# Seven small tables by matmul instead of six, and one block of other work per tile, in a recommendation tower

## The diff under test

Table 22 (1,250 rows) moves from the gathers to the lookups: 19 gathers and seven lookups a tile. The two groups of lookups (five tables, two tables) get a PSUM bank each, and a lookup waits only for the sums of its own group of the tile ahead; VectorE adds both groups' parts between the two halves. For the bank, `acc_second` becomes one bank, filled by eight steps, with two `acc_first` banks of four steps: a round, four a tile. TensorE does the four rounds of a tile without a break, then all the rest. The last dense product writes 33 rows (32 of no use) instead of one. `top2` is loaded later, into space that the setup leaves, and the semaphores `folded` and `gram_ready` are split by tile of the turn.

```diff
-TABLES8, TABLES10 = (9, 12, 16, 17, 23), (25,)
+TABLES8, TABLES10 = (9, 12, 16, 17, 23), (22, 25)
...
+LAST_STRIP = STRIP // 2 + 1
...
-        acc_second = [ctx.enter_context(nc.psum_tensor(f"acc_second{i}", [P, 512], F32)) for i in range(2)]
+        acc_second = ctx.enter_context(nc.psum_tensor("acc_second", [P, 512], F32))
...
-        acc_look = ctx.enter_context(nc.psum_tensor("acc_look", [P, 512], F32))
+        acc_look = [ctx.enter_context(nc.psum_tensor(f"acc_look{i}", [P, 512], F32)) for i in range(2)]
...
-        SUMS_BY = ((0, 9, 4), (9, 18, 5), (18, FIELDS, 6))
-        EARLY_LOOK8, EARLY_LOOK10 = 6, 2
+        SUMS_BY = ((0, 5, (0, 1)), (5, 10, (2, 3)), (10, 16, (4,)), (16, 22, (5,)), (22, FIELDS, (6,)))
+        EARLY_LOOK8 = 1
...
                 for h in range(2):
                     if look and h == 1:
-                        add_parts(i, q, 1, (q + 1) % 2, int(not late_look))
+                        for group in range(2):
+                            add_parts(i, q, 1, (q + 1) % 2, group)
...
-                wait_for(pe, look_added, through(i, q, 2, 2 * more + group))
+                wait_for(pe, look_added, through(i, q, 2, 2 * more + group - 1))
...
-                        ins = nc.tensor.matmul(acc[0:1, cols], top3[:, k:k + 1], hid2[:, k, cols],
+                        ins = nc.tensor.matmul(acc[0:LAST_STRIP, cols],
+                                               vecs[:, VEC_TOP3 + k:VEC_TOP3 + k + LAST_STRIP], hid2[:, k, cols],
                                                start=(k == 0), stop=(k == RES2 - 1))
...
             def tile(i, q, look=True):
-                for n in range(BANKS_PER_TILE):
-                    triple_banks(i, BANKS_PER_TILE * q + n)
-                    if n == SUMS_AFTER:
-                        sum_cross(i, q - 1)
-                        if look:
-                            look_up(i, q, 2, 0)
-                        sum_pairs(i, q - 1)
-                    if n == MIDDLE_AFTER:
-                        for r in MIDDLE_RESULTS:
-                            mlp_result(i, q - 1, r)
-                for r in LAST_RESULTS:
-                    mlp_result(i, q - 1, r)
+                for m in range(ROUNDS_PER_TILE):
+                    triple_round(i, ROUNDS_PER_TILE * q + m)
+                if look:
+                    look_up(i, q, 2, 0)
+                sum_cross(i, q - 1)
                 if look:
                     look_up(i, q, 2, 1)
-                for lo, hi, r in SUMS_BY:
+                sum_pairs(i, q - 1)
+                for lo, hi, results in SUMS_BY:
                     sum_triples(i, q, lo, hi)
-                    mlp_result(i, q - 1, r)
+                    for r in results:
+                        mlp_result(i, q - 1, r)
```

More of the change, by code:

```diff
@@ L23 @@
 BANK_STEPS = 4
-BANKS_PER_HALF = HALF // BANK_STEPS
-BANKS_PER_TILE = 2 * BANKS_PER_HALF
-BANKS_PER_BLOCK = TILES_PER_BLOCK * BANKS_PER_TILE
+ROUND_STEPS = 2 * BANK_STEPS
+ROUNDS_PER_HALF = HALF // ROUND_STEPS
+ROUNDS_PER_TILE = 2 * ROUNDS_PER_HALF
+DONE = 3
+DONE_PER_TILE = DONE * ROUNDS_PER_TILE
+DONE_PER_BLOCK = TILES_PER_BLOCK * DONE_PER_TILE
 ROWS8, ROWS10 = 1000, 1250
-TABLES8, TABLES10 = (9, 12, 16, 17, 23), (25,)
+TABLES8, TABLES10 = (9, 12, 16, 17, 23), (22, 25)
 ORDER = tuple(f for f in range(FIELDS) if f not in TABLES8 + TABLES10) + TABLES8 + TABLES10
@@ L126, in build, with onehots_in @@
         diag = [sb(f"diag{i}", [P, HALF, FIELDS1, G])[:, :, :, :] for i in range(2)]
-        def onehots_in(flat, at):
-            eight = flat[0:SMALL_PARTS, at:at + SMALL_BLOCKS8 * P // 2].bitcast(BF16).rearrange(
+        WORDS8, WORDS10 = SMALL_BLOCKS8 * P // 2, SMALL_BLOCKS10 * P // 2
+        def onehots_in(flat8, at8, flat10, at10):
+            eight = flat8[0:SMALL_PARTS, at8:at8 + WORDS8].bitcast(BF16).rearrange(
                 "p (a f n) -> p a f n", a=PER8, n=P)
-            at += SMALL_BLOCKS8 * P // 2
-            ten = flat[0:SMALL_PARTS, at:at + SMALL_BLOCKS10 * P // 2].bitcast(BF16).rearrange(
+            ten = flat10[0:SMALL_PARTS, at10:at10 + WORDS10].bitcast(BF16).rearrange(
                 "p (a f n) -> p a f n", a=PER10, n=P)
@@ L139, in build @@
         trip2 = sb("trip2", [P, KEPT, BLOCK])
-        first_onehots = onehots_in(trip1[:, :, :].rearrange("p j n -> p (j n)"), 0)
-        second_onehots = onehots_in(pairs[1].rearrange("p t c -> p (t c)"), 0)
-        later_onehots = onehots_in(sums_flat, 0)
+        late = sb("late", [P, max(FIELDS1 * FIRST, 9 * BLOCK)])
+        flat = trip1[:, :, :].rearrange("p j n -> p (j n)")
+        first_onehots = onehots_in(flat, 0, flat, WORDS8)
+        second_onehots = onehots_in(pairs[1].rearrange("p t c -> p (t c)"), 0, late, 0)
+        later_onehots = onehots_in(sums_flat, 0, sums_flat, WORDS8)
         small_parts = sb("small_parts", [SMALL_PARTS, SMALL_CHUNKS, SPLITS, EMB], BF16)
@@ L167, in build @@
         top1 = sb("top1", [P, 2, TOP1])
-        top2 = sb("top2", [P, TOP1 // P, TOP2])
-        vecs = sb("vecs", [P, VECTORS])
+        at = WORDS8 + WORDS10
+        top2 = sums_flat[:, at:at + TOP1 // P * TOP2].rearrange("p (m n) -> p m n", n=TOP2)
+        vecs = sb("vecs", [P, VECTORS + LAST_STRIP])
         bias = sb("bias", [P, 1])
@@ L174, in build @@
         zero_one = sb("zero_one", [P, 2])
-        late = sb("late", [P, max(FIELDS1 * FIRST, 9 * BLOCK)])
         z = late[:, 0:2 * BLOCK].rearrange("p (m n) -> p m n", n=BLOCK)
@@ L199, in build @@
         acc_first = [ctx.enter_context(nc.psum_tensor(f"acc_first{i}", [P, 512], F32)) for i in range(2)]
-        acc_second = [ctx.enter_context(nc.psum_tensor(f"acc_second{i}", [P, 512], F32)) for i in range(2)]
+        acc_second = ctx.enter_context(nc.psum_tensor("acc_second", [P, 512], F32))
         acc_z = ctx.enter_context(nc.psum_tensor("acc_z", [P, 512], F32))
-        acc_look = ctx.enter_context(nc.psum_tensor("acc_look", [P, 512], F32))
+        acc_look = [ctx.enter_context(nc.psum_tensor(f"acc_look{i}", [P, 512], F32)) for i in range(2)]
         acc_mlp = [ctx.enter_context(nc.psum_tensor(f"acc_mlp{i}", [P, 512], F32)) for i in range(2)]
-        ring = [acc_z, acc_look] + acc_mlp
+        ring = [acc_z, acc_look[0]] + acc_mlp
         ids_loaded = sem("ids_loaded")
@@ L213, in build @@
         small_loaded = sem("small_loaded")
+        top2_loaded = sem("top2_loaded")
         identity_ready = sem("identity_ready")
@@ L244, in build @@
         look_added = sem("look_added")
-        gram_ready = sem("gram_ready")
-        folded = sem("folded")
+        gram_ready = [sem(f"gram_ready{i}") for i in range(TILES_PER_BLOCK)]
+        folded = [sem(f"folded{i}") for i in range(TILES_PER_BLOCK)]
         z_done = sem("z_done")
@@ L251, in build @@
         y_stored = sem("y_stored")
-        end_pairs, end_wide = acc_look, acc_mlp + acc_first
-        end_narrow, end_y = (acc_second[0], acc_second[1]), acc_look
+        end_pairs, end_wide = acc_look[0], acc_mlp + acc_first
+        end_narrow, end_y = (acc_second, acc_look[1]), acc_look[0]
         end = slice(BLOCK - P, BLOCK)
@@ L274, in build @@
         JOBS = WIDE2_FROM + len(wide2_jobs)
-        SUMS_AFTER = 1
         FIRST_RESULTS = 4
-        EARLY_AFTER = {1: 4, 3: 5, 5: 6}
-        MIDDLE_AFTER, MIDDLE_RESULTS = 4, (0, 1)
-        LAST_RESULTS = (2, 3)
-        SUMS_BY = ((0, 9, 4), (9, 18, 5), (18, FIELDS, 6))
-        EARLY_LOOK8, EARLY_LOOK10 = 6, 2
-        IDS_AFTER = 3
+        EARLY_AFTER = {0: 4, 1: 5, 2: 6}
+        SUMS_BY = ((0, 5, (0, 1)), (5, 10, (2, 3)), (10, 16, (4,)), (16, 22, (5,)), (22, FIELDS, (6,)))
+        EARLY_LOOK8 = 1
+        IDS_AFTER = 2
         ONEHOTS = PER8 + PER10
@@ L292, in build @@
         RESULTS = RES1 + RES2 + 1
-        SMALL_LOADS = 3
+        SMALL_LOADS = 2
         LOOK_EARLY = (14, 17)
@@ L315, in through, with own_through @@
             return i * (TILES_PER_BLOCK * each) + (q * each + more)
+        def own_through(i, q, each):
+            return i * each + (q // TILES_PER_BLOCK + 1) * each
         def columns(q):
@@ L347, in _ @@
             sp.dma_start(w1_rows, w1.rearrange("i l m -> i (l m)")).then_inc(w1_loaded, 16)
-            sp.dma_start(vecs[:, :], vectors).then_inc(vecs_loaded, 16)
+            sp.dma_start(vecs[:, 0:VECTORS], vectors).then_inc(vecs_loaded, 16)
             sp.dma_start(dense_rows, dense).then_inc(dense_loaded, 16)
@@ L357, in _ @@
                 small_loaded, 16)
-            sp.dma_start(top2[:, :, :], w_top2.rearrange("(m p) n -> p m n", p=P)).then_inc(small_loaded, 16)
             for k in (1, 2):
@@ L381, in _ @@
                 cols = columns(t)
-                sp.wait_ge(triples_copied, 2 * BANKS_PER_TILE * (t + 1))
+                sp.wait_ge(triples_copied, DONE_PER_TILE * (t + 1))
                 sp.dma_start(trip2[SECOND:FULL, 0:UNFOLDED, cols],
-                             trip2[0:CROSS, UNFOLDED:NC, cols]).then_inc(folded, 16)
```

(150 more changed lines are left out.)

## The program it belongs to

```python
e = stack([tbl_f[ids[:, f]] for f in range(26)], axis=1)     # (2048, 26, 32)
x1 = einsum('bik,bjk,hij->bhk', e, e, W1) + b1
x2 = einsum('bik,bjk,hij->bhk', x1, e, W2) + b2
z = sum(concatenate([x1, x2], axis=1), axis=-1)              # (2048, 256)
h = concatenate([z, dense_ctx], axis=1)                      # (2048, 272)
h = maximum(h @ W_top1 + b_top1, 0)                          # 512
h = maximum(h @ W_top2 + b_top2, 0)                          # 256
y = h @ W_top3                                               # (2048, 1)
```

## Where the time went without the edit

| | |
|---|---|
| time, median of 3 (lowest to highest) | 481.85 us (481.12 to 486.14) |
| the profiled execution: time, span | 481.1 us, 479.4 us |
| TensorE matmuls | 440.7 us busy (92%), 6762 |
| VectorE | 377.4 us (79%) |
| GpSimd | 333.8 us (70%) |
| ScalarE | 188.4 us (39%) |
| mean granted TensorE clock | 0.975 |
| chain that ended last, by engine | GpSimd 69%, issue 20%, TensorE 7%, VectorE 2%, DMA 1% |

### Its profile

How to read it: one execution, slowest core, us unless ns; L and a number is a source line. 1 busy time by engine, 2 the same in 40 slices (tenths; PEclk the granted TensorE clock), 3 DMA queues, 4 the chain that set the end, 5 groups by cost and what they waited for, 6 DMA issues and landing times.

```text
span 479.4 us, 16741 instructions
## 1 busy us (share of the span) xinstructions
PE 440.7 (92%) x6762; PEld 412.0 (86%) x6762; DVE 377.4 (79%) x1330; ACT 188.4 (39%) x516; POOL 333.8 (70%) x328
## 2 busy tenths in 40 slices
PE   2993878898999999999999999999999999999898
PEld 1463777897999999999999999989898999998797
DVE  5989999969988879696959698795959696946701
ACT  7649532421525252524242424334252524242331
POOL 6877877777777777777777777777777777771000
PEclk9996979998999999999999999999999999999899
DMA  7611121021121202020202020201112020100000
GB/s 262 213 25 47 18 54 14 15 57 20 28 51 26 51 13 61 14 62 12 61 12 61 12 61 13 61 12 40 34 23 52 13 61 12 28 15 21 2 18 1
DMA packets 21264, 19.84 MB, mean 41 GB/s; under 512 B 6080, under 2 KB 18016, under 8 KB 21232
## 3 DMA queue, kind: packets, MB, share of 16 engines
q1 hardware_dynamic: 10992, 14.15, 9.2%
q0 software_dynamic: 10240, 5.26, 7.5%
HBM read 16.23 MB, written 0.01 MB: 34 GB/s over the span
## 4 chain that ended last, share of the span: by engine, by line
POOL 69%; issue 20%; PE 7%; DVE 2%; DMA 1%; POOLq 0%; ACT 0%; DVEq 0%
POOL rows L414 69%; PE acc_first L809 2%; PE acc_z L836 1%; PE acc_second L819 1%; PE acc_z L845 1%; DMA rows<-in_tbl,ids_all 1%; DMA ids_all<-in_ids 1%; DVE diag L645 0%; DVE pairs L648 0%; PE acc_mlp L888 0%; DVE raw L627 0%; POOLq L111 0%; PE acc_second L976 0%; DVE pairs L664 0%; PE acc_mlp L879 0%
## 5 line engine op out<-in xcount | busy, mean ns | idle before, releaser
L414 POOL DMA_INDIRECT rows<-in_tbl,ids_all x320 | 332.9, 1040 | 99.2 <-issue 97.2
L809 PE MATMUL acc_first<-diag,pairs 128*63 128x108 f32 (+1 forms) x2048 | 132.6, 266 | 16.8 <-DVE pairs L664 16.0
L809 PEld LDWEIGHTS acc_first<-diag,pairs 128*63 128x63 f32 (+1 forms) x2048 | 105.5, 139 | 25.7 <-issue 12.3
L836 PE MATMUL acc_z<-trip,weights 127*128 127x128 f32 x832 | 101.2, 277 | 1.1 <-ACT weights L1024 0.7
L1065 ACT COPY trip<-acc_first 127x432 f32<-127x432 f32 x128 | 66.3, 518 | 81.3 <-PE acc_first L809 81.2
L836 PEld LDWEIGHTS acc_z<-trip,weights 127*128 127x128 f32 x832 | 96.4, 192 | 1.4 <-ACT weights L1024 0.9
L819 PE MATMUL acc_second<-diag,pairs 128*64 128x40 f32 (+1 forms) x2048 | 86.7, 219 | 0.0
L819 PEld LDWEIGHTS acc_second<-diag,pairs 128*64 128x64 f32 (+1 forms) x2048 | 83.2, 126 | 0.0
L645 DVE COPY diag<-raw 32x416 f32<-32x416 f32 x128 | 71.7, 560 | 3.4 <-DVE raw L627 0.2
L627 DVE STREAM_TRANSPOSE raw<-rows 128x832 f32<-128x832 f32 x16 | 28.5, 1784 | 57.4 <-DMA rows<-in_tbl,ids_all 57.2
L648 DVE TENSOR_TENSOR pairs<-raw 128x288 f32<-128x288 f32 (+8 forms) x288 | 71.4, 321 | 0.0
(11 more groups left out here) (128 smaller groups left out, 411.5 us busy)
## 6 DMA issues: line engine op xcount, KB each, us to landing
ids_int<-in_ids_small SPq DMA_DIRECT2D x17, 384.0 KB, 5.6
rows<-in_tbl,ids_all POOLq DMA_INDIRECT x320
trip<-trip SPq DMA_DIRECT2D x16, 108.0 KB
weights<-in_L_rec_W SPq DMA_DIRECT2D x2, 512.0 KB, 9.7
top<-in_W_top SPq DMA_DIRECT2D x2, 512.0 KB, 9.6
gram<-trip SPq DMA_DIRECT2D x16, 59.5 KB
pairs<-in_rows_small SPq DMA_DIRECT2D x1, 800.0 KB, 7.9
weights<-in_L_rec_W SPq DMA_DIRECT2D x1, 384.0 KB, 8.4
```

Source lines behind the costliest of these rows:

```text
L414: nc.gpsimd.indirect_dma_start(out=rows[t % 2][:, EMB * f:EMB * (f + 1)], out_offset=None, in_=tables[f], in_offset=bass.IndirectOffsetOnA ...
L809: ins = nc.tensor.matmul(acc_first[n % 2][lo:hi, FIELDS1 * G * x:FIELDS1 * G * (x + 1)], pairs[half % 2][:, t, lo:hi], diag[half % 2][:, t ...
L836: nc.tensor.matmul(acc_z[:, cols], weights1[0:FIRST, j, :], trip1[0:FIRST, j, cols], start=(j == 0), stop=False)
```

## A guess before measuring

GpSimd's gathers (27.0 us a tile) and TensorE (25.2 us) were taken to set the loop's pace. 481.9 - 6.5 (waits) + 3.5 (TensorE's tiles) + 1 (setup) gave about 480 us, range 473 to 489.

## Timing with the edit

The edit cost 4.1% of the run time.

The changed kernel takes 499.86 us (median of 4, 498.27 to 504.19) against 481.49 us before (478.91 to 486.14): ratio 1.041, 95% interval 1.032 to 1.051. It is slower by 18.4 us by the medians. The profiled execution is the slowest of the four: 504.19 us with a span of 502.3 us, at a mean granted clock of 0.959 (before: span 479.4 us, 0.975). Of the 13 runs of the kernel before that were made beside the experiments, two (487.72 and 491.43 us) were in a slower state and are left out of its time there, 481.71 us, the median of the other eleven.

A forecast was written before the change was run, and what follows sets the result against it.

The forecast's parts named there:

- the sum: Whole kernel: 481.9 - 6.5 + 3.5 + 1 us, about 480 us, no change within 1% (chance 0.49).
- waits that come back: TensorE's waits for gathered products: 5.5 us towards the loop's end and about 1 us in the last tile can be regained.
- TensorE's longer tiles: TensorE in the loop: ten more matmuls, fewer shape changes and a fresh wait, together about +0.25 us a tile, +3.5 us for 14.
- the setup: VectorE before the loop: splitting a sixth more table rows was allowed +1 us.
- The one way to end slower that the forecast named: TensorE's tiles: matmul shape changes cost nothing already, so +1.0 us a tile stays, about 490 us; slower by over 1%: 0.22.
- the new wait for the copy of the first sum: TensorE, triple sums right after pair sums: waits for 0.27 us of ScalarE plus hand-overs; the like wait cost 0.5 us.
- the reading of the engines: Loop pace: GpSimd's gathers take 27.0 us a tile, TensorE is next at 25.2 us, so most gather savings lie off the path.
- 21.6 us that the forecast reckoned for 16 gathers: GpSimd: 16 gathers fewer at 1.35 us each take away 21.6 us of its work, most of it off the path.

## Review

### Why the prediction was wrong

**The main cause.** The forecast was about 480 us, no change; measured were 499.86 us against 481.49. The forecast priced engines, waits and transfers, but not where TensorE's code lies. In the changed program the loop of TensorE begins at another place, and its code is loaded again in every turn: the queue that loads instructions moved 66 packets instead of 20. Each of five turns of the loop cost 3.2 to 6.1 us, 23.5 us in all in the profiled execution: a pause of 2.7 to 3.3 us, and at four of the five slow matmuls behind it. With TensorE's loop placed at the start of a block of code (256 instructions by the count) and nothing else altered, the changed kernel took 479.07 us, with 22 packets and no pause; with the loop placed 100 slots into a block, 500.28 us and 66 packets. And the kernel before, its loop placed 100 slots in, got the same 66 packets and five pauses, and its single run took 488.98 us. The likely reason is that the loop then touches eight blocks instead of seven; no run separates that from the starting slot itself.

**What the Trainium skill says of it.** The Trainium skill, "Runtime: NRT & Kernel Launch", section "Instruction fetch mechanics", gives TensorE's instruction store as 128 KiB, 2,048 instructions, refilled in blocks of 256. This case agrees with the block: a packet is 16.4 KB, and about 257 instructions if one block is loaded ahead. By an estimate from the page's figures, 2,048 over 256, eight blocks would fit the store. In the runs the loops that touch seven blocks by the count stayed and those that touch eight did not; why, no run shows. The same section says that a taken branch stalls where its target is outside a window of two pages. The measurement differs for TensorE: the kernel before jumps back some 1,700 instructions with no packet on the instruction queue, and its tiles behind the first three turns take 25.1 us like the others.

**The step that failed** was the sum: 481.9 us, less 6.5 for waits that come back, plus 3.5 for TensorE's longer tiles, plus 1 for the setup. It put the turn of the loop at nothing, without a reason, as if TensorE's code were always there. The runs showed 20.8 us for it (499.86 against 479.07 us with the loop's place alone altered), and the range up to 489 us had no room for that. The one way to end slower that the forecast named, that merging TensorE's other work into one block returns nothing and each tile grows by 1.0 us, did not happen: with the place put right a tile grew by 0.34 us.

**What the terms measured**, between the profiled executions of the kernel before and of the changed one with its loop at the start of a block (spans 479.4 and 476.0 us):

- The waits that could come back were put at 6.5 us: 5.5 us read as waits for products late in the loop, and 1 us in the last tile. By the lengths of the tiles they were 9.3 us: 5.3 us in the loop and 4.0 us in the last tile, whose products had come late. That the 5.5 us nearly match is luck. They hold a wait of 2.4 us in the setup, which did not come back (it is 4.7 us in the changed kernel); the four in the loop are 3.2 us, and the rest of the 5.3 us is in smaller stops. The one in the setup:

```profile
110.79 0.96 PE L809 MATMUL acc_first<-diag,pairs 128*64 128x108 f32 x16 [2.36 <-DVE pairs L664]
```

- TensorE's tile was to grow by 0.25 us. It grew from 25.11 to 25.45 us on average, over the eleven tiles of the loop by 3.7 us, where 3.5 were put for fourteen. In it, the new wait for the copy of the first sum is 0.35 to 0.45 us, against about 0.5 expected.
- The setup was to cost 1 us more. The last product of the tile that first follows it comes at 139.2 us instead of 136.9: 2.2 us. This is the least certain term: in the two other profiled executions of the changed kernel's work, which differ from this one in the place of TensorE's loop, it comes at 140.4 and 142.2 us.
- Sum: -9.3 + 3.7 + 2.2 = -3.4 us; the spans differ by 3.4. Measured over all runs with the place of the code put right, the change makes the kernel 0.5 to 0.8% faster (479.07 against 481.71 us; ratio 0.992, interval 0.988 to 0.996).

So the reading of the engines was right in the main: of the 21.6 us that the forecast reckoned for 16 gathers, 9.3 came back, and TensorE's tile comes out nearly even. But that the sum without the code comes so close to 479 us is in part luck, for its two mis-sized terms, the waits and the setup, err in opposite directions. As the priced terms nearly cancel, one unpriced term decided the sign.

### What to carry to other kernels

When a program has a large loop on an engine, count its instructions and where it begins before pricing a change: here loops that by the count lie within seven blocks of 256 ran without loading code, those that reached into an eighth loaded it again every turn, and 82 more instructions ahead of the loop are enough to make the difference by that count (16 + 82 + 1,729 = 1,827, over 1,792). What another program's limit is, no run here shows. Fix the loop's first slot where the language allows it, so that work in the setup can't move it. In a profile, look at the packets of the instruction queue in both kernels first: here a pause at a regular place, without a releaser or with a doubtful one, went together with more packets than the program has blocks.

### What the runs showed of the hardware

The loading of code can cost more than its wait: behind a pause of 2.71 us the granted clock stood at 0.50 for 2.91 us, and 32 matmuls took 3.14 us; behind a pause of 2.96 us at another turn the clock stayed up and 32 took 1.70 us. The Trainium skill, "TensorE: Matmul & The Clock Gate", Part 1, describes a clock gate that follows how busy TensorE has lately been, with levels of 1.2 and 2.4 GHz. The two levels agree with the rows here.

And an engine that is made later meets fewer waits for others: the same reloading cost the changed kernel some 21 us (500.28 against 479.07), and the kernel before some 7 to 8 us (488.98 against 481.71; spans 487.2 and 479.4). Its five turns lost 17.3 us, but 9.3 us of waits, mostly for late gathers, were then gone.
